# Norms by halves with factors on POOL, two more buffers, FFN rows of 76 words and a new order of steps

**Trace summary.** One profiled execution on the slowest core, in us unless ns is written; L12 is line 12 of the kernel. 1 busy time (PEld: TensorE's weight loads), 2 busy tenths in 40 slices (PEclk: granted clock), 3 DMA queues, 4 the chain that ended last, 5 costly groups with the idle time before them and its releaser, 6 DMA issues.

```text
span 888.9 us, 45434 instructions
## 1 busy us (share of the span) xinstructions
PE 763.1 (86%) x20896; PEld 560.9 (63%) x20896; DVE 654.2 (74%) x1889; ACT 461.7 (52%) x905; POOL 0.2 (0%) x4
## 2 busy tenths in 40 slices
PE   3799898989999999989999999999798998857661
PEld 1356465866688657856677657866486657744661
DVE  3877696579968888579858986889657793878453
ACT  4475755537564756457554747475554635340321
POOL 0000000000000000000000000000000000000000
PEclk9799999999999999999999999999999999957875
DMA  9500000000000100010000000010000000000000
GB/s 226 180 2 1 26 2 4 3 8 23 4 4 4 51 3 5 3 52 3 5 3 26 29 3 4 4 52 3 3 4 27 4 4 4 4 26 3 4 27 24
DMA packets 4862, 19.22 MB, mean 22 GB/s; under 512 B 1089, under 2 KB 1601, under 8 KB 4033
## 3 DMA queue, kind: packets, MB, share of 16 engines
q1 hardware_dynamic: 4672, 16.32, 5.9%
HBM read 12.13 MB, written 4.19 MB: 18 GB/s over the span
## 4 chain that ended last, share of the span: by engine, by line
PE 67%; DVE 19%; issue 7%; ACT 5%; DMA 0%; ACTq 0%; DVEq 0%
PE bank L635 13%; PE bank L644 12%; PE ring L742 9%; PE ring L716 6%; PE ring L615 5%; PE ring L756 3%; PE ring L730 3%; DVE bn L420 3%; PE ring L601 3%; PE ring L773 3%; PE ring L597 3%; PE ring L657 2%; ACT y L366 1%; DVE mv L423 1%; PE ring L624 1%
## 5 line engine op out<-in xcount | busy, mean ns | idle before, releaser
L328 ACT ACTIVATE pT<-bank,shift,k_scale 128x512 f32<-128x512 f32 x256 | 185.2, 774 | 144.0 <-PE bank L635 142.9
L635 PE MATMUL bank<-qT,kT 64*128 64x512 f32 x512 | 166.7, 656 | 9.9 <-ACT pT L328 8.9
L644 PEld LDWEIGHTS bank<-vv,pT 128*64 128x64 f32 x4096 | 132.0, 138 | 55.4 <-issue 53.2
L644 PE MATMUL bank<-vv,pT 128*64 128x65 f32 x4096 | 149.9, 225 | 2.1 <-issue 1.0
L742 PEld LDWEIGHTS ring<-wdn,tok 64*64 64x64 f32 x2048 | 76.1, 246 | 8.8 <-issue 5.3
L742 PE MATMUL ring<-wdn,tok 64*64 64x64 f32 x2048 | 78.1, 309 | 2.8 <-ACT tok L374 2.7
L773 PEld LDWEIGHTS ring<-ga,tok 64*32 64x32 f32 x4096 | 45.9, 115 | 52.7 <-issue 51.1
L635 PEld LDWEIGHTS bank<-qT,kT 64*128 64x128 f32 x512 | 49.1, 188 | 45.1 <-ACT pT L328 28.9
L773 PE MATMUL ring<-ga,tok 64*32 64x32 f32 x4096 | 54.2, 204 | 25.3 <-issue 23.9
L716 PE MATMUL ring<-gb,xq 32*32 32x64 f32 x4096 | 55.9, 239 | 14.0 <-issue 10.5
L716 PEld LDWEIGHTS ring<-gb,xq 32*32 32x32 f32 x4096 | 50.1, 143 | 27.0 <-issue 18.1
(11 more groups left out here) (120 smaller groups left out, 1084.8 us busy)
## 6 DMA issues: line engine op xcount, KB each, us to landing
xin<-in_x SPq DMA_DIRECT2D x8, 512.0 KB, 3.4
out<-ydn SPq DMA_DIRECT2D x8, 512.0 KB, 2.8
wdn<-in_w_down SPq DMA_DIRECT2D x1, 2048.0 KB, 22.9
gb<-in_a_up SPq DMA_DIRECT2D x2, 512.0 KB, 9.3
gb<-in_b_up SPq DMA_DIRECT2D x2, 512.0 KB, 12.7
ga<-in_a_down SPq DMA_DIRECT2D x2, 512.0 KB, 15.9
ga<-in_b_down SPq DMA_DIRECT2D x2, 512.0 KB, 19.2
bdn<-in_bias_down SPq DMA_DIRECT2D x1, 512.0 KB, 23.4
```

Of the source, the lines that this page charges most:

```text
L328: A.activation(pT[:, n % RING, :], banks[h][:, :], ACT.Exp, bias=shift[:, 0:1], scale=k_scale[b % 2][:, i % T, h:h + 1]).then_inc(S["probs ...
L635: M(banks[h][:, :], kT[DH * h:DH * h + DH, kt * P:(kt + 1) * P], qT[DH * h:DH * h + DH, qh * BANK:(qh + 1) * BANK], start=True, stop=True) ...
L644: last = M(banks[2 + h][G * j:G * j + G, VW * q:VW * q + VW], pT[:, i % RING, P * q + G * j:P * q + G * j + G], vv[b % 2][:, kt, h, :], st ...
```

**Timings so far.**

| | before |
|---|---|
| median of 3 runs | 890.55 us (887.78 to 893.08) |
| the profiled execution: time, span | 890.63 us, 888.9 us |
| PE busy | 763.1 us (86%) |
| VectorE (DVE) busy | 654.2 us (74%) |
| ScalarE (ACT) busy | 461.7 us (52%) |
| GpSimd (POOL) busy | 0.2 us |
| window 250 to 350 us: PE, DVE, ACT busy | 95.30, 79.80, 59.40 us |
| window 750 to 820 us: PE, DVE, ACT busy | 50.70, 56.29, 19.74 us |
| window 820 to 889 us: PE, DVE, ACT busy | 33.63, 30.96, 17.26 us |
| DVE, each small operation of a norm's factors | 166 to 175 ns |
| DVE, statistics of one tile of y (line 420) | 279 ns |

**Reference program.**

```python
def kmoe(x_flat, W_router, A, B, scale, bias, d_in1, d_in2, d_out1, d_out2, top_k):
    vals, idx = jax.lax.top_k(x_flat @ W_router.T, top_k)
    probs = jax.nn.softmax(vals, axis=-1)
    xs = x_flat.reshape(-1, d_in1, d_in2)
    Y = jnp.einsum('nkoi,nij,nkpj->nkop', A[idx], xs, B[idx])
    return jnp.einsum('nkop,nk->nop', Y, probs).reshape(-1, d_out1 * d_out2) * scale + bias
...
h = gelu(kmoe(x_flat, W_up, A_up, B_up, ..., 32, 32, 64, 64, 2))
y = kmoe(h, W_down, A_down, B_down, ..., 64, 64, 32, 32, 2)
...
x = x + layernorm(attention(layernorm(x)))
x = x + layernorm(ffn(layernorm(x)))
```

**Change tried.** The three norms ahead of the router (norm1, norm_y, norm2) are cut into halves of four tiles, a and b, each with its own statistics, factors, application and, for norm_y, its own addition. The factors of all four norms are made on POOL, by 16 operations instead of 12. The buffers x2n and oT, which had lain over xn and xnT, get their own memory. A row of hid takes 76 words instead of 64, of which 64 hold data. The order of steps is new throughout; of it the first line and the last lines are shown.

```diff
+HID = 76
...
-norm_y.4/1 norm2.0/1 norm2.1/1
+dstage2.2/-1 norm2b.0 scores.3/1 dstage2.3/-1 norm1a.0/2 scores.4/1 dstage2.4/-1 scores.5/1 xq.0 dstage2.5/-1 norm2b.1
...
+gelu.1 gelu.2 gelu.3 scores.14/1 values.22/1 values.23/1 rms.0/2 values.24/1 dlogits.0 dlogits.1 dlogits.2 norm_ya.2/1
+norm_ya.3/1 dlogits.3 scores.15/1 dlogits.4 norm2a.0/1 dlogits.5 dlogits.6 dlogits.7 values.25/1 norm2a.1/1 kT.0/2 top2.1 kT.1/2
+qT.0/2 route.1 prob.1 qT.1/2 values.26/1 values.27/1 dgather_a.0 dgather_a.1 dgather_a.2 values.28/1 dgather_a.3 dgather_b.0
+dgather_b.1 dgather_b.2 values.29/1 dgather_b.3 dgather_a.4 dgather_a.5 values.30/1 dgather_a.6 values.31/1 dgather_b.4
+dgather_a.7 spread.1 oT.1/1 dgather_b.5 dstage1.0 dstage1.1 wo.1/1 norm2a.2/1 norm_yb.0/1 scores.0/2 dstage1.2 dstage1.3
+values.0/2 dgather_b.6 dgather_b.7 scores.1/2 norm_yb.1/1 dstage2.0 dstage2.1 scores.2/2 values.1/2 values.2/2 values.3/2
+norm_yb.2/1 norm_yb.3/1
...
+HALVES = {name + part: (name, half) for name in ("norm1", "norm_y", "norm2") for half, part in enumerate("ab")}
...
-        x2n = xn
+        x2n = sb("x2n", [P, T, C])
...
-        oT = xnT
+        oT = sb("oT", [P, N])
...
-        tok = sb("tok", [P, G * F1])
+        tok = sb("tok", [P, G * HID])
...
-        dn_a, dn_b, hid = [a[:, :].rearrange("q (g p) -> q g p", g=G) for a in (gb, ga, tok)]
+        dn_a, dn_b = [a[:, :].rearrange("q (g p) -> q g p", g=G) for a in (gb, ga)]
+        hid = tok[:, :].rearrange("q (g p) -> q g p", g=G)[:, :, 0:F1]
...
-                    sp.wait_ge(S["x2_ready"], b + 1)
+                    sp.wait_ge(S["x2_ready"], 2 * (b + 1))
...
+            def apply(norm, dst, src, tiles):
+                for t in tiles:
+                    last = A.activation(dst[:, t, :], src[:, t, :], ACT.Identity, scale=factor[:, NORM_SLOT[norm], 0, t:t + 1],
+                                        bias=factor[:, NORM_SLOT[norm], 1, t:t + 1])
+                last.then_inc(S[norm + "_applied"], 1)
...
-                elif step in NORM_SLOT and i in (2, 3):
-                    dst, src = normed(step, b)
-                    if i == 2:
-                        act.wait_ge(S[step + "_ready"], b + 1)
-                        if step == "norm1" and b >= 1:
-                            act.wait_ge(S["ring_filled"], CLOSED["xnT", b - 1, 1])
-                        if step == "norm1" and b >= 2:
-                            act.wait_ge(S["xq_ready"], 2 * (b - 1))
-                            act.wait_ge(S["ring_filled"], CLOSED["xt", b - 2, 1])
-                        if step == "norm2" and b + 1 < B:
-                            act.wait_ge(S["ring_filled"], CLOSED["xnT", b + 1, 1])
-                        elif step == "norm2":
-                            act.wait_ge(S["xq_ready"], 2 * b)
-                            act.wait_ge(S["ring_filled"], CLOSED["xt", b - 1, 1])
-                    for t in range(4 * i - 8, 4 * i - 4):
-                        last = A.activation(dst[:, t, :], src[:, t, :], ACT.Identity, scale=factor[:, NORM_SLOT[step], 0, t:t + 1],
-                                            bias=factor[:, NORM_SLOT[step], 1, t:t + 1])
-                    last.then_inc(S[step + "_applied"], 1)
+                elif step in HALVES and i == 2:
+                    norm, half = HALVES[step]
+                    dst, src = normed(norm, b)
+                    if norm == "norm1" and b >= 1:
+                        act.wait_ge(S["ring_filled"], CLOSED["xnT", b - 1, half])
+                    if norm == "norm2" and b >= 1:
+                        act.wait_ge(S["ring_filled"], CLOSED["xt", b - 1, half])
+                        act.wait_ge(S["xq_ready"], 2 * b - 1 + half)
+                    act.wait_ge(S[norm + "_ready"], 2 * b + half + 1)
+                    apply(norm, dst, src, range(4 * half, 4 * half + 4))
+                elif step == "end" and i in (2, 3):
+                    act.wait_ge(S["end_ready"], b + 1)
+                    apply(step, ydn, ydn, range(4 * i - 8, 4 * i - 4))
...
-            def statistics(step, src):
-                for t in range(T):
+            def statistics(norm, count, src, tiles):
+                for t in tiles:
                     chain(V.bn_stats(bn[:, t, :], src[:, t, :]))
                 chain.settle()
-                for t in range(T):
-                    chain(V.bn_aggr(mv[:, NORM_SLOT[step], t, :], bn[:, t, :]))
+                for t in tiles[:-1]:
+                    chain(V.bn_aggr(mv[:, NORM_SLOT[norm], t, :], bn[:, t, :]))
+                V.bn_aggr(mv[:, NORM_SLOT[norm], tiles[-1], :], bn[:, tiles[-1], :]).then_inc(S[norm + "_stats"], 1)
                 chain.settle()
-
-            def factors(step):
-                a, c = (1.0 + EPS, EPS * EPS) if step == "norm1" else (1.0, EPS)
-                chain.then(V.tensor_scalar(rv[:, 0:T], mv[:, NORM_SLOT[step], :, 1], a, c, ALU.mult, ALU.add))
-                slot = NORM_SLOT[step]
-                rsqrt(T, factor[:, slot, 0, :])
-                V.scalar_tensor_tensor(out=factor[:, slot, 1, :], in0=mv[:, slot, :, 0], scalar=-1.0, in1=factor[:, slot, 0, :],
-                                       op0=ALU.mult, op1=ALU.mult).then_inc(S[step + "_ready"], 1)
+                dve.wait_ge(S[norm + "_stats"], count)
...
+                elif step in HALVES and i == 0:
+                    norm, half = HALVES[step]
+                    if norm == "norm1":
                         dve.wait_ge(x_loaded[b % 2], 16 * (b // 2 + 1))
-                    elif step == "norm_y":
-                        dve.wait_ge(S["ring_by_D"], EMPTIED["wo", b, 1]["D"])
-                    elif step == "end":
-                        filled("dstage2", b, 0)
-                        filled("dstage2", b, 1)
-                        if b >= 1:
-                            dve.wait_ge(S["out_stored"], 16 * b)
-                        at = OPENED["dstage2", b, 0] % 4 * BANK
-                        flat = ydn[:, :, :].rearrange("q t c -> q (t c)")
-                        V.transpose(flat.rearrange("q (o p) -> q p o", p=D1), ring[:, at:at + 2 * BANK].rearrange("q (t p) -> q p t", p=D1))\
-                            .then_inc(S["ring_by_D"], 2)
-                        dve.wait_ge(S["ring_by_D"], EMPTIED["dstage2", b, 1]["D"])
-                        chain.then(V.tensor_tensor(ydn[:, :, :], ydn[:, :, :], bdn[:, :].rearrange("p (t c) -> p t c", t=T), ALU.add))
-                    statistics(step, normed(step, b)[1])
-                elif step in NORM_SLOT and i == 1:
-                    factors(step)
-                elif step == "norm_y" and i == 4:
-                    dve.wait_ge(S["norm_y_applied"], 2 * (b + 1))
+                    elif norm == "norm_y":
+                        dve.wait_ge(S["ring_by_D"], EMPTIED["wo", b, half]["D"])
+                    statistics(norm, 2 * b + half + 1, normed(norm, b)[1], range(4 * half, 4 * half + 4))
+                elif step in HALVES and i == 3:
+                    half = HALVES[step][1]
+                    tiles = slice(4 * half, 4 * half + 4)
+                    dve.wait_ge(S["norm_y_applied"], 2 * b + half + 1)
                     if b >= 2:
                         dve.wait_ge(S["out_ready"], b - 1)
-                    V.tensor_tensor(x2[b % 2][:, :, :], xin[b % 2][:, :, :], y[:, :, :], ALU.add).then_inc(S["x2_ready"], 1)
-                    dve.wait_ge(S["x2_ready"], b + 1)
+                    V.tensor_tensor(x2[b % 2][:, tiles, :], xin[b % 2][:, tiles, :], y[:, tiles, :], ALU.add).then_inc(S["x2_ready"], 1)
+                    dve.wait_ge(S["x2_ready"], 2 * b + half + 1)
...
+        @block.gpsimd
+        def _(pool):
+            R = nc.gpsimd
+            chain = Count(pool, S["pool_chain"])
+
+            for step, b, i in PROGRAM:
+                if (step in HALVES or step == "end") and i == 1:
+                    norm, half = HALVES[step] if step in HALVES else ("end", 0)
+                    n, count = (4, 2 * b + half + 1) if step in HALVES else (T, b + 1)
+                    slot, tiles = NORM_SLOT[norm], slice(4 * half, 4 * half + n)
+                    mean, rstd = mv[:, slot, tiles, 0], factor[:, slot, 0, tiles]
+                    a, c = (1.0 + EPS, EPS * EPS) if norm == "norm1" else (1.0, EPS)
+                    pool.wait_ge(S[norm + "_stats"], count)
+                    chain.then(R.tensor_scalar(pv[:, 0:n], mv[:, slot, tiles, 1], a, c, ALU.mult, ALU.add))
+                    chain.then(R.tensor_scalar(ps[:, 0:n].bitcast(I32), pv[:, 0:n].bitcast(I32), -0.5, float(0x5F3759DF), ALU.mult, ALU.add))
+                    for k in range(3):
+                        chain.then(R.tensor_tensor(pt[:, 0:n], ps[:, 0:n], ps[:, 0:n], ALU.mult))
+                        chain.then(R.tensor_tensor(pt[:, 0:n], pt[:, 0:n], pv[:, 0:n], ALU.mult))
+                        chain.then(R.tensor_scalar(pt[:, 0:n], pt[:, 0:n], -0.5, 1.5, ALU.mult, ALU.add))
```

(60 more changed lines are left out.)

**Predicted.** PE was taken to bound the kernel wherever two sequences overlap. The longer rows were to save 39 us and the rest 0: 890.5 - 39 = 851 us, with 852 predicted, between 832 and 880.

**After the run.** New time over old: 0.993, so faster.

| | before | after |
|---|---|---|
| median of 13 runs each | 887.92 us (884.97 to 893.08) | 885.02 us (875.25 to 896.93) |
| ratio, 95% interval | | 0.993 [0.9905, 0.9955] |
| the profiled execution: time, span | 890.63, 888.9 us | 878.59, 876.8 us |
| PE / VectorE / ScalarE / POOL busy | 763.1 / 654.2 / 461.7 / 0.2 us | 760.4 / 598.6 / 466.0 / 198.0 us |

The ratio leaves out, as slow, the four runs of the kernel after that took 891 to 897 us, more than 1.5% above its fastest; over all 13 the medians differ by 2.9 us, a ratio of 0.997. By the ratio the change is worth about 6 us, not the forecast 38. The profiled execution of after is one of its fastest, and the kernel after scatters over 22 us where the kernel before scatters over 8.

The account below looks back on a forecast made before the run.

Parts of the forecast that it names:

- Where the second router's loads lose their time: Second router's weight loads: 246 ns against 134 in the later stage, because its weights lie 64 words apart, not through accumulation.
- The forecast's own argument against accumulation: First router: it accumulates in one bank too, yet its 128-column matmuls need only 17.7/128 = 138 ns each.
- What 76 words do about it: Second router's step: if 76 words spread reads as well as whole rows, it falls from 78.1 to about 39 us.
- That the step's saving reaches the end: The chain runs through the second router's step, so 8 x 4.9 = 39 us leave the path.
- That the rest comes to nothing: VectorE's relief, POOL's latency, the halves, the two buffers and the new order: counted as 0 together.
- VectorE's 65 us: VectorE loses 32 sets of 12 operations of about 170 ns, some 65 us, mostly hidden.
- The rival: Reads at 76 words stay slow; POOL's latency adds about 1 us to each of seven sets: about 897 us; slower 0.07.

**Why the prediction was wrong.**

The main cause of the measured 0.7% is the rows of 76 words, which shortened the second router's step from 78.1 to 72.6 us: put alone into the kernel before they gave a ratio of 0.9945 [0.9908, 0.9981], and taken alone out of the kernel after they left 1.0022 [0.9989, 1.0055]. The direction was right; 852 us was forecast, with 832 to 880 as the range, and 885.02 came. The kernel before was measured anew beside the other versions, which is why its time stands here as 887.92, 894.21 and 889.87 us.

- **Where the second router's loads lose their time: right.** The forecast put the slow step down to the spacing of the weights in memory and not to accumulation in one bank. That was shown by a version of the kernel after in which each of the eight sequences read the second router's weights at another spacing, from other words of the same tile and with the same amount of work: 1 or 2 words apart the same accumulating step took 4.2 to 4.4 us a sequence, against 9.8 with 64 words. The forecast's own argument against accumulation did not carry this. It read the first router's 138 ns, a share of busy time, as small; by that measure a matmul of the second router needs only 78.1/2048 = 38 ns, and by mean duration the two are alike (296 and 309 ns). That the conclusion was right all the same is in part luck.
- **What 76 words do about it: wrong, and this is the step that failed.** The forecast let 76 words spread the reads "as well as whole rows do", for 39 us. They took 5.5 us off the step, 78.1 to 72.6. By the version with eight spacings the loss has two parts: about 3.5 to 4 us of each sequence for any spacing of 4 words or more (7.8 to 8.2 us at 4, 8 and 16), and about 1.8 us more at 64 words (9.8, against 8.0 at 65). Padding rows of 64 words can touch the second part only, and 76 words, at 8.9 to 9.1 us, took less than half of it. The Trainium skill, page "Advanced Engine Details and Errata", section "SBUF Cachelines", says that SBUF has lines of 16 bytes and "Need at least two hits on a cacheline to absorb SRAM access latency"; the run agrees, 2 words (two to a line) being fast and 4 (one to a line) slow. The Trainium skill's page "SBUF — State Buffer", in the note on lines under "Door 1", counts a spacing of 4 fp32 as free; here 4 words are as slow as 8 (4.1 us for 128 matmuls at both), and the measurement decides.
- **That the step's saving reaches the end: right.** PE was on the path there: 5.5 us less of its busy time gave 0.55% in the kernel before (0.2 to 0.9% by its interval), and 5.5/888 is 0.6%. Whether the forecast 39 us would have come through as fully is not shown.
- **That the rest comes to nothing: right as a sum, wrong in its parts.** The forecast held VectorE's 65 us to be mostly hidden, and POOL's longer latency to cost only in bare stretches, where the halves would give it back. The sum held: without the longer rows the rest of the change left a ratio of 1.0022. But the kernel before with its factors on POOL alone took 926.7 us against 889.87, about half of it lost in the overlapped stretch (606.0 us against 586.8), and the kernel after with its factors on VectorE 945.1 against 894.21. A set of factors takes 4.4 to 5.6 us on POOL (8.4 once, at the start) and 2.4 on VectorE. In the old order ScalarE waited for POOL (3.18 us at one such place, against 0.18 before) with exponentials behind it in its queue, PE idled 2.36 us for those, and then the granted clock fell to 0.50 for some 6 us. In the new order VectorE, which then makes seven sets for each sequence instead of four, holds up the router and the gathers: PE waited 8.5 us for the weights' spread and 7.3 for the gathers' buffers in six sequences, against 0.0 and 0.6 with the factors on POOL. So the new order pays for POOL's latency and POOL pays for the new order, and together they stand where the old pair stood. The two buffers alone gave nothing either: 893.17 us against 889.87.
- **The rival** (76 words no faster than 64, POOL's latency about 1 us at seven places, 897 us) was half right: it saw the small effect of the rows. It put the price of POOL far too low for an order not made for it (37 us), and too high for the new one: with rows of 64 words again, the kernel after took 897.35 us against 894.21 for the kernel before, a ratio of 1.0022, about 2 us and not 7. That 897.35 falls on the rival's 897 is luck.

How much of the new pair is the order, how much the halves, wasn't taken apart. Nor was it shown why the kernel after scatters over 22 us (875.25 to 896.93) where the kernel before scatters over 8.

**What to carry to other kernels.**

Before padding a tile against slow strided weight loads, measure the load at a few spacings inside one kernel: here the loss had a part that padding can shift (0.9 us in 4.9) and a larger one that went only at 1 or 2 words apart (4.0 against 2.2). An engine that was 74% busy could not give its small serial work to a slower engine without a new order, although PE was the busier one: the latency of the chain counted where its reader, ScalarE, had other work queued behind it. And parts of a change that lean on each other are worth undoing one at a time from the whole, besides trying them alone: POOL's factors alone cost 3.8%, and the same factors taken out of the new order left a kernel 5.6% slower than the one before.

**What the runs showed of the hardware.**

Weight loads of 64 fp32 columns ran at the pace of contiguous ones up to a spacing of 2 words (2.1 to 2.2 us for 128 matmuls) and at about half of it from 4 words on (3.9 to 4.1), with a further 0.9 us at 64 words that 65 words did not have; 76 words lay between (4.4 to 4.6).

An operation of POOL on four or eight columns took 0.20 us, with one every 0.28 us, against 0.17 and 0.20 on VectorE. Now and then one took far longer. POOL's timeline in the kernel after:

```profile
438.23 0.20 POOL L594 TENSOR_TENSOR ps<-pt,ps 128x4 f32<-128x4 f32 x1
438.51 1.22 POOL L591 TENSOR_TENSOR pt<-ps 128x4 f32<-128x4 f32 x1
439.81 0.20 POOL L592 TENSOR_TENSOR pt<-pt,pv 128x4 f32<-128x4 f32 x1
```

VectorE's at the same time:

```profile
438.46 1.22 DVE L499 TENSOR_TENSOR ydn<-x,ydn 128x1024 f32<-128x1024 f32 x1
```

Of 14 POOL operations that took over 0.8 us, 11 ran under one of VectorE's additions of two SBUF tiles of 1024 columns, and about as long as it did (1.1 to 1.3 us); the other three lay in the preparation, under VectorE operations of 2048 columns. The Trainium skill, page "GPSIMD Engine Reference", section "1. Specifications", says that POOL shares its SBUF interfaces with VectorE and names operations with two SBUF inputs among those that contend; this trace agrees, with 1.22 us in place of 0.20.
